# A graph attention block on one core: norm statistics and softmax sums through ScalarE's accumulator, inverse roots by Sqrt and a Newton step, the last bias inside the weights

## Chip, cores, metric

One core of a Trainium2 chip runs the whole program. The time is the device time of one execution in microseconds, a median of several runs. Engines: PE (TensorE; PEld its weight loads), DVE (VectorE), ACT (ScalarE), POOL (GpSimd), SP (SyncE), and 16 DMA engines.

## What is computed

6250 nodes with 256 features, 106250 edges sorted by their target, all in float32. A layer norm, a graph transformer layer (attention over the incoming edges of each node, 8 heads of 32, then a feed-forward of 1024), and a last linear layer, each with a residual:

```python
h = layernorm(x)
xn = layernorm(h) * g1 + b1n
q, k, v = xn @ Wq + bq, xn @ Wk + bk, xn @ Wv + bv           # (n, 8, 32)
scores = einsum('ehd,ehd->eh', q[dst], k[src] + (ef @ We + be)) * scale * ew
ex = exp(scores - segment_max(scores, dst)[dst])
out = segment_sum(ex / segment_sum(ex, dst)[dst] * v[src], dst) @ Wo + bo
h1 = h + alpha * out                                         # res0
h2 = h1 + beta * (gelu((layernorm(h1) * g2 + b2n) @ W1 + b1) @ W2 + b2)
y = x + h2                                                   # res1
return y + (layernorm(y) @ Wf.T + bf)
```

## The kernel before

It has three stages. `node_stage` (to about 240 us) normalises x, writes a table of keys and values (512 floats a node) and a table of queries and two residual terms, finds the first edge of each node, and sorts the nodes by degree into 49 windows of 128 nodes, one node per partition. `general_stage` treats nodes with more edges than a window's slots; here it has next to nothing to do. `window_stage` is what the change is about.

A window w has `CAP[w]` edge slots, the largest degree in it: 9, 11, 38, 26, 25 and then falling, 19 for windows 15 to 19, 18 to window 24, 17 to 29, 16 to 34, 15 to 38, 14 to 42, 13 to 45, 12, 12, 11. Its slots are cut into chunks of at most six (`chunk_sizes`). POOL gathers one row of the key and value table per slot and partition with one indirect DMA each (`gather`), into a ring of 54 slots; a place comes free when PE has summed it (`agg_done`).

DVE, PE and ACT run a loop over w = 0 to 53, with an order written out by hand. Loop w scores the chunks of window w+1, weighs and sums those of window w, and carries older windows through the dense layers:

- DVE: `scaled`, `masked`, `maximum`, `difference` of window w make the exponents' arguments; `attention(w-1)` takes the sums from PSUM and divides; `output(w-5)`; `chunk` (`key` adds the projected edge features, `product` multiplies by the query, `reduce` sums 32 features) for the first chunk of window w+1; `shifts`; `weigh` (values times exponentials) for the first chunk of window w; `residual1(w-3)`, `residual0(w-1)`; the other `weigh`s with `statistics` (bn_stats) between them; `moments` (bn_aggr), `denominator`, `variances`, `inverse`; the other chunks of window w+1.
- PE: `turn` and `spread` (transposes and projection of edge features, a chunk ahead of DVE), `block_out(w-3)` (second feed-forward matmul), `attention_turn`, `attention_out(w-1)`, `sums` of the first chunk, `norms_turn`, `last_layer(w-4)`, `hidden(w-2, 0)`, `sums` of the second chunk, `hidden(w-2, 1)`, the other `sums`.
- ACT: `query`, `exponent(w)`, copies out of PSUM (`efT_copy`, `attention_copy`), `masks(w+2)`, `norms`, `norms_copy`, `efT_copy` of the third chunk, `gelu(w-2, 0)` and `(w-2, 1)`, `table_back` (a one-element Exp that brings the Exp table back), and the `efT_copy` of any fourth chunk. GELU and Exp lie in different tables, so each loop has two table loads.
- POOL: gathers, the edge and node rows of a coming window (`edges`, `nodes`), and in each window once `power`, then `scatter` (a finished window's output). `power` raises variance + eps to -0.5:

```python
pool.wait_ge(veps_done, w)
nc.gpsimd.tensor_tensor(rstd[:], veps[:], half[:], ALU.pow).then_inc(rstd_done, 1)
```

`product` of a window's first chunk waits for `exponent` of the window before (`exp_done`), because exponentials and query share a PSUM bank. The bias of the last layer is a matmul of a row of ones with the bias row (line 1006).

Of the kernel before, what the change touches and what calls it, by code (L numbers as in the profile page):

```python
# [5 lines left out]
ALU = mybir.AluOpType  # L6
ACT = mybir.ActivationFunctionType
AX = mybir.AxisListType
# [699 lines left out]
def window_stage(nc, t, keep):  # L708

    with ExitStack() as ctx:  # L710
        sb, ps, sem = declare(ctx, nc)
        ident = keep["ident"]
        EDB, NDB, EWB, RSB = 3, 7, 3, 3
# [12 lines left out]
        mx, den, inv = sb("mx", [P, H]), sb("den", [P, H]), sb("inv", [P, H])  # L726

        we3, wo, wf, w1, w2, b1, bf, ones = (keep[n] for n in ("we3", "wo", "wf", "w1", "w2", "b1", "bf", "ones"))
# [7 lines left out]
        bn, mv = sb("o_bn", [P, 2, 6]), sb("o_mv", [P, 2, 2])  # L736
        veps, rstd, shift = sb("o_veps", [P, 2]), sb("o_rstd", [P, 2]), sb("o_shift", [P, 2])
        half = sb("o_half", [P, 2])
# [3 lines left out]
        out = [sb(f"o_out{i}", [P, D]) for i in range(2)]  # L742
# [13 lines left out]
        slot_made, slot_done, half_made, fill_done = sem("slot_made"), sem("slot_done"), sem("half_made"), sem("fill_done")  # L756
# [3 lines left out]
        den_done, wv_done, agg_done, att_done = sem("den_done"), sem("wv_done"), sem("agg_done"), sem("att_done")  # L760
        wo_ps, res0_done, w2_ps, res1_done = sem("wo_ps"), sem("res0_done"), sem("w2_ps"), sem("res1_done")
        stat0_done, stat1_done, veps_done = sem("stat0_done"), sem("stat1_done"), sem("m_veps_done")
        rstd_done, shift_done, norm_done = sem("m_rstd_done"), sem("m_shift_done"), sem("norm_done")
        h_ps, gelu_done, wf_ps, out_done = sem("h_ps"), sem("gelu_done"), sem("wf_ps"), sem("out_done")
        out_dma = [sem(f"out_dma{i}") for i in range(2)]
# [14 lines left out]
        for w in range(LAST):  # L780
            NORMS.append(NORMS[-1] + inside(w - 2) + inside(w - 4))

# [38 lines left out]
        def _(sp):  # L821
# [13 lines left out]
            sp.dma_start(bf[:], t["bf"].rearrange("(a n) -> a n", a=1)).then_inc(w_in, 16)  # L835
# [5 lines left out]
        def _(pool):  # L841
# [33 lines left out]
            def power(w):  # L875
                pool.wait_ge(veps_done, w)
                nc.gpsimd.tensor_tensor(rstd[:], veps[:], half[:], ALU.pow).then_inc(rstd_done, 1)

            def scatter(y):
# [3 lines left out]
                                        out[y % 2][:], None).then_inc(out_dma[y % 2], 16)  # L883
# [6 lines left out]
            nc.gpsimd.memset(half[:], -0.5).then_inc(half_made, 1)  # L890
            pool.wait_ge(half_made, 1)
            known, powered = 2, 0
            for g in range(G):
# [10 lines left out]
            for w in range(powered + 1, LAST):  # L904
                if inside(w - LAG):
                    scatter(w - LAG)
# [791 lines left out]
```

## Time and profile before

| | us |
|---|---|
| median of 3 runs | 1653.6 |
| lowest, highest run | 1643.3, 1655.3 |
| the profiled execution | 1645.6 |
| its span, first to last instruction | 1643.8 |

| engine | busy us | share of the span |
|---|---|---|
| PE | 1355.9 | 82% |
| DVE | 1364.8 | 83% |
| POOL | 1130.5 | 69% |
| ACT | 589.6 | 36% |

How to read it: a row of the timeline is one instruction or a few merged ones, with its start, its duration, its engine and line and, in brackets, how long the engine was idle before it and what ended that. Neighbouring instructions overlap a little, so the distance of two starts can be less than a duration. The issuing time of an indirect DMA on POOL (0.3 us) counts as idle, released by "issue", though POOL can do nothing else in it.

### The profile page before, as it was taken

What the parts mean: (1) busy time and instruction counts of PE and PEld (TensorE: products, weight loads), DVE (VectorE), ACT (ScalarE), POOL (GpSimd) and SP (SyncE); (2) the same over time, 40 slices, a digit from 0 to 9 for tenths busy, and PEclk for the clock granted to TensorE, in tenths of its full rate; (3) what the DMA queues carried; (4) which work ended last, traced back from release to release, by engine and by line L of the source; (5) the groups of instructions that cost most, each with busy time, mean ns of one, the idle gap of its engine ahead of it and who ended that gap; (6) DMA issues with size and microseconds to landing.
All of it is one profiled execution on the core that took longest, in us unless ns stands there. A gap on an engine that the chain in (4) does not pass through costs nothing. (4 is left out here: it accounts for less than half of the span.)

```text
span 1643.8 us, 21456 instructions
## 1 busy us (share of the span) xinstructions
PE 1355.9 (82%) x7371; PEld 1119.9 (68%) x7371; DVE 1364.8 (83%) x1799; ACT 589.6 (36%) x1353; POOL 1130.5 (69%) x1284
## 2 busy tenths in 40 slices
PE   4676873667988889888888888988988999999985
PEld 2343643556877767777777777877777787877874
DVE  4778642899999999989898989898898899888851
ACT  7732221121323323333333333333433434344442
POOL 3864347757777777777777777777777777777611
PEclk9988995778999999999999999999999999999997
DMA  5764349757777777777777777776776777676500
GB/s 179 239 226 149 145 179 310 229 162 222 220 230 217 215 221 219 216 219 215 218 218 222 211 218 212 218 223 205 218 219 205 215 219 213 208 208 205 163 7 14
DMA packets 110971, 330.78 MB, mean 201 GB/s; under 512 B 21934, under 2 KB 31151, under 8 KB 110735
## 3 DMA queue, kind: packets, MB, share of 16 engines
q0 software_dynamic: 83744, 286.48, 57.7%
q1 hardware_dynamic: 27118, 42.92, 7.3%
q8 instruction: 61, 1.00, 0.2%
q14 instruction: 48, 0.39, 0.1%
HBM read 290.79 MB, written 38.54 MB: 200 GB/s over the span
## 5 line engine op out<-in xcount | busy, mean ns | idle before, releaser
L870 POOL DMA_INDIRECT ring<-kv_table,edge x863 | 822.2, 953 | 272.8 <-issue 259.8
L944 PE MATMUL m_agg<-ring,ident 128*128 128x256 f32 x1726 | 417.7, 391 | 34.2 <-DVE ring L1238 33.9
L944 PEld LDWEIGHTS m_agg<-ring,ident 128*128 128x128 f32 x1726 | 324.3, 195 | 79.7 <-DVE ring L1238 39.6
L1176 DVE TENSOR_TENSOR ring<-ring,m_ep 128x1536 f32<-128x1536 f32 (+3 forms) x165 | 253.9, 1539 | 62.0 <-DMA ring<-kv_table,edge 58.2
L1188 DVE TENSOR_TENSOR ring<-ring,m_x 128x1536 f32<-128x1536 f32 (+3 forms) x165 | 255.5, 1549 | 15.1 <-ACT m_x L1083 4.9
L1196 DVE TENSOR_REDUCE score<-ring 128x48 f32<-128x1536 f32 (+3 forms) x165 | 255.4, 1548 | 8.9
L1238 DVE TENSOR_TENSOR ring<-ring,m_x 128x1536 f32<-128x1536 f32 (+3 forms) x158 | 240.9, 1535 | 3.6 <-ACT m_x L1083 3.6
L997 PE MATMUL m_v<-w,hT 128*128 128x256 f32 x784 | 188.5, 395 | 50.7 <-DVE o_out L1313 50.7
L934 PE MATMUL m_ep<-we,efT 99*128 99x96 f32 (+3 forms) x1184 | 169.1, 284 | 52.5 <-ACT efT L1066 38.2
L997 PEld LDWEIGHTS m_v<-w,hT 128*128 128x128 f32 x784 | 149.9, 196 | 79.7 <-DVE o_out L1313 60.0
L934 PEld LDWEIGHTS m_ep<-we,efT 99*128 99x128 f32 (+2 forms) x1184 | 154.8, 200 | 69.4 <-ACT efT L1066 52.5
L986 PEld LDWEIGHTS m_h<-normT,w 128*128 128x128 f32 x1568 | 186.1, 192 | 18.0 <-issue 15.6
L986 PE MATMUL m_h<-normT,w 128*128 128x128 f32 x1568 | 195.4, 278 | 0.0
L1119 ACT ACTIVATE hT<-m_h,b 128x128 f32<-128x128 f32 x392 | 111.7, 367 | 230.8 <-PE m_h L986 230.8
L923 PE MATMUL m_turn<-ident,edge 128*99 128x128 f32 (+2 forms) x592 | 98.9, 287 | 45.6 <-ACT normT L1109 31.5
L1066 ACT ACTIVATE efT<-m_turn 99x512 f32<-99x512 f32 (+2 forms) x165 | 90.3, 547 | 102.6 <-PE m_turn L923 102.6
L923 PEld LDWEIGHTS m_turn<-ident,edge 128*99 128x99 f32 (+2 forms) x592 | 76.5, 169 | 60.9 <-issue 25.7
L388 PE MATMUL n_pkv<-wn,xT 128*128 128x512 f32 x196 | 104.5, 659 | 14.1 <-DVE kv L476 13.8
L1109 ACT ACTIVATE normT<-m_turn 128x512 f32<-128x512 f32 (+1 forms) x51 | 29.6, 580 | 187.0 <-PE m_turn L971 187.0
L1094 ACT ACTIVATE attT<-m_turn 128x256 f32<-128x256 f32 x49 | 18.8, 383 | 196.7 <-PE m_turn L952 196.7
L476 DVE TENSOR_TENSOR kv<-n_pkv,bias 128x512 f32<-128x512 f32 x49 | 33.7, 688 | 48.1 <-PE n_pkv L388 43.9
L881 POOL DMA_INDIRECT out<-o_out,nid x49 | 51.1, 1044 | 31.4 <-DVE o_out L1313 23.6
(164 smaller groups left out, 1613.8 us busy)
## 6 DMA issues: line engine op xcount, KB each, us to landing
node_table<-nt SPq DMA_DIRECT2D x49, 384.0 KB, 3.0
ring<-kv_table,edge POOLq DMA_INDIRECT x863, 3.7
kv_table<-kv SPq DMA_DIRECT2D x49, 256.0 KB, 2.6
x<-in_x SPq DMA_DIRECT2D x7, 896.0 KB, 6.5
w<-in_W SPq DMA_DIRECT2D x2, 1024.0 KB
blk<-in_dst,blk_no POOLq DMA_INDIRECT x50, 4.0
edge<-in_edges,ptr_i POOLq DMA_INDIRECT x49, 5.0
nd<-node_table,nid POOLq DMA_INDIRECT x49, 5.1
```

The costliest lines, as they stand in the source:

```text
L388: last = pe.matmul(pkv[n % 2][:], xT[n % XTB][:, c], wn[:, c, 0:2 * D], start=c == 0, stop=c == KC - 1)
L870: pool.indirect_dma_start(ring[:, PLACE[g] + i, :], None, t["kv"][:, :], bass.IndirectOffsetOnAxis(ap=edge[v % EDB][:, s0 + i, ED + 1:ROW] ...
L923: m = pe.transpose(p_turn[0:n, j * P:(j + 1) * P], flat[:, j * TURN:j * TURN + n], ident[:])
L934: m = pe.matmul(p_ep[g % 2][:, third * DH:third * DH + cols], efT[g % 2][0:n, j], we3[0:n, j % 2, 0:cols], start=j % 2 == 0, stop=j % 2 == ...
L944: m = pe.matmul(p_agg[:, 0:D], ident[:], ring[:, PLACE[g] + i, D:2 * D], start=s0 + i == 0, stop=s0 + i == CAP[v] - 1)
L986: m = pe.matmul(p_h[part][:, i * P:(i + 1) * P], w1[:, c, f * P:(f + 1) * P], normT[:, 0, c], start=c == 0, stop=c == KC - 1)
L997: pe.matmul(p_v[:, 0:D], hT[:, f], w2[:, f], start=f == 0, stop=False)
L1119: m = nc.scalar.activation(hT[:, f], p_h[part][:, i * P:(i + 1) * P], ACT.Gelu, bias=b1[:, f:f + 1])
L1176: nc.vector.tensor_tensor(a, a, p_ep[g % 2][:, 0:k * DH].rearrange("p (k d) -> p k d", d=DH).unsqueeze(2).broadcast_to([P, k, H, DH]), ALU.add
L1188: nc.vector.tensor_tensor(a, a, p_q.unsqueeze(1).broadcast_to([P, k, D]), ALU.mult).then_inc(pr_done, 1)
L1196: nc.vector.tensor_reduce(score[v % 2][:, s0:s0 + k], heads(ring[:, PLACE[g]:PLACE[g] + k, 0:D]), AX.X, ALU.add).then_inc(red_done, 1)
L1238: nc.vector.tensor_tensor(a, a, exps(v)[:, s0:s0 + k].unsqueeze(3).broadcast_to([P, k, H, DH]), ALU.mult).then_inc(wv_done, 1)
```

## The change

- `power` and its semaphores go. ACT gets `moments(w)`: an Identity with scale -1/256 whose accumulator gives minus the mean (`centre`), a Square with that as bias whose accumulator gives the sum of squared deviations, both for res0 of window w-1 and res1 of window w-3, then a Sqrt of variance + eps. It stands behind the third `efT_copy` and ahead of the GELUs.
- DVE loses bn_stats and bn_aggr. `variances` moves ahead of `shifts`, which now makes 1/sqrt by a reciprocal of the square root and one Newton step: five dependent operations on two columns.
- Scores are negated, so that the row minimum can be the bias of the exponential. `maximum` becomes `lowest`, `difference` goes, `exponent` is one activation per head with its sum in the accumulator, and `denominator` goes.
- The bias of the last layer goes into its weights: normalised rows are copied with 1 added (`norms_copy`), `final_weights` adds (bias - column sum) / 256 to every weight, and the ones matmul goes. The first layer's bias is mended in the same way (`lnd`).
- `scatter` runs one window later in POOL's order, from three out buffers instead of two.

```diff
-            def power(w):
-                pool.wait_ge(veps_done, w)
-                nc.gpsimd.tensor_tensor(rstd[:], veps[:], half[:], ALU.pow).then_inc(rstd_done, 1)
...
-                if FIRST[powered + 3] == g:
-                    powered += 1
-                    power(powered)
-                    if inside(powered - LAG):
-                        scatter(powered - LAG)
+                if FIRST[stored + LAG + 3] == g:
+                    scatter(stored)
+                    stored += 1
...
                 for c in range(KC):
-                    pe.matmul(p_v[:, 0:D], normT[:, 1, c], wf[:, c], start=c == 0, stop=False)
-                pe.matmul(p_v[:, 0:D], ones[:], bf[:], start=False, stop=True).then_inc(wf_ps, 1)
+                    m = pe.matmul(p_v[:, 0:D], normT[:, 1, c], wf[:, c], start=c == 0, stop=c == KC - 1)
+                m.then_inc(wf_ps, 1)
...
-                act.wait_ge(soft_done, 4 * w + 4)
+                act.wait_ge(soft_done, 3 * w + 3)
+                if w:
+                    act.wait_ge(inv_done, w)
                 e = ex0[:, 0:CAP[w]] if w in wide else p_x[:, 0:CAP[w] * H].rearrange("p (s h) -> p s h", h=H)
-                nc.scalar.activation(e, score[w % 2][:, 0:CAP[w]], ACT.Exp).then_inc(exp_done, 1)
+                for h in range(H):
+                    m = nc.scalar.activation(e[:, :, h], score[w % 2][:, 0:CAP[w], h], ACT.Exp, bias=mn[:, h:h + 1],
+                                             scale=-1.0, accum_out=den[:, h:h + 1])
+                m.then_inc(exp_done, 1)
...
+            def moments(w):
+
+                if w >= 2:
+                    act.wait_ge(shift_done, shifts_before(w) + 1)
+                for n, (y, a, done) in enumerate(((w - 1, res0, res0_done), (w - 3, res1, res1_done))):
+                    if inside(y):
+                        act.wait_ge(done, y + 1)
+                        nc.scalar.activation(norm[:, n], a[y % RSB][:], ACT.Identity, scale=-1.0 / D,
+                                             accum_out=centre[:, n:n + 1]).then_inc(centred, 1)
+                act.wait_ge(centred, CENTRED[w + 1])
+                for n, (y, a) in enumerate(((w - 1, res0), (w - 3, res1))):
+                    if inside(y):
+                        nc.scalar.activation(norm[:, n], a[y % RSB][:], ACT.Square, bias=centre[:, n:n + 1],
+                                             accum_out=squares[:, n:n + 1]).then_inc(squared, 1)
+                act.wait_ge(squared, CENTRED[w + 1])
+                nc.scalar.activation(sd[:], squares[:], ACT.Sqrt, bias=eps[:], scale=1.0 / D).then_inc(sd_done, 1)
...
                 if len(todo) > 2:
                     efT_copy(todo[2])
+                if stats(w):
+                    moments(w)
                 if inside(w - 2):
                     gelu(w - 2, 0)
                     gelu(w - 2, 1)
+                if stats(w):
                     table_back()
...
             def variances(w):
-                if w in use_norm:
...
+                dve.wait_ge(squared, CENTRED[w])
+                nc.vector.tensor_scalar(veps[:], squares[:], 1.0 / D, EPS, ALU.mult, ALU.add).then_inc(veps_done, 1)
 
             def shifts(w):
 
+                n = shifts_before(w)
+                dve.wait_ge(sd_done, w - 1)
+                dve.wait_ge(veps_done, w - 1)
+                nc.vector.reciprocal(inv_sd[:], sd[:]).then_inc(rstd_done, 1)
+                dve.wait_ge(rstd_done, 4 * n + 1)
+                nc.vector.tensor_tensor(sq[:], inv_sd[:], inv_sd[:], ALU.mult).then_inc(rstd_done, 1)
+                dve.wait_ge(rstd_done, 4 * n + 2)
+                nc.vector.scalar_tensor_tensor(out=vsq[:], in0=sq[:], scalar=-0.5, in1=veps[:],
+                                               op0=ALU.mult, op1=ALU.mult).then_inc(rstd_done, 1)
+                dve.wait_ge(rstd_done, 4 * n + 3)
                 if w > 2:
                     dve.wait_ge(norm_done, NORMS[w])
...
+                nc.vector.scalar_tensor_tensor(out=rstd[:], in0=vsq[:], scalar=1.5, in1=inv_sd[:],
+                                               op0=ALU.add, op1=ALU.mult).then_inc(rstd_done, 1)
+                dve.wait_ge(rstd_done, 4 * n + 4)
+                nc.vector.tensor_tensor(shift[:], centre[:], rstd[:], ALU.mult).then_inc(shift_done, 1)
+
+            def final_weights():
+
+                dve.wait_ge(wf_sum, 1)
+                nc.vector.scalar_tensor_tensor(out=bf[:], in0=p_h[1][:, 0:D], scalar=-1.0, in1=bf[:],
+                                               op0=ALU.mult, op1=ALU.add).then_inc(wf_prep, 1)
+                dve.wait_ge(wf_prep, 1)
+                for c in range(KC):
+                    nc.vector.scalar_tensor_tensor(out=wf[:, c], in0=bf[:], scalar=1.0 / D, in1=wf[:, c],
+                                                   op0=ALU.mult, op1=ALU.add).then_inc(wf_prep, 1)
...
                     masked(w)
-                    maximum(w)
-                    difference(w)
+                    lowest(w)
...
                 if w in use_norm:
+                    variances(w)
                     shifts(w)
+                if w == 1:
+                    final_weights()
...
-                if inside(w):
-                    denominator(w)
-                if stats(w):
-                    variances(w)
                 if inside(w):
                     inverse(w)
```

## Rows read from the trace of the kernel before

**Rows 1.** Waits of DVE, 800 to 900 us: engine, line, releaser: us, times, longest

```profile
DVE ring L1176 <- DMA ring<-kv_table,edge: 6.6, 3, 4.0
```

**Rows 2.** Waits of DVE, 1400 to 1450 us, same columns

```profile
DVE att L1256 <- PE m_agg L944: 5.1, 3, 1.7
```

**Rows 3.** Timeline of POOL: start, us, engine, line, operation [idle before]

```profile
1008.18 0.95 POOL L870 DMA_INDIRECT ring<-kv_table,edge  x1 [0.30 <-issue]
1009.16 0.73 POOL L877 TENSOR_TENSOR o_rstd<-o_veps,o_half 128x2 f32<-128x2 f32 x1
1010.09 1.04 POOL L881 DMA_INDIRECT out<-o_out,nid  x1 [0.20 <-DVE o_out L1313]
```

**Rows 4.** Timeline of POOL, last waits for the ring, and the next

```profile
355.90 1.62 POOL L870 DMA_INDIRECT ring<-kv_table,edge  x1 [10.40 <-PE m_agg L944]
...
407.45 0.96 POOL L870 DMA_INDIRECT ring<-kv_table,edge  x1 [0.30 <-DVE ring L1176]
...
1546.96 0.72 POOL L877 TENSOR_TENSOR o_rstd<-o_veps,o_half 128x2 f32<-128x2 f32 x1 [2.92 <-DVE o_veps L1299]
```

**Rows 5.** Timeline of DVE: `attention` of windows 33, 34 and 45

```profile
1262.41 0.48 DVE L1256 SCALAR_TENSOR_TENSOR att<-m_agg,has,inv 128x256 f32<-128x256 f32 x1 [0.29 <-PE m_agg L944]
...
1288.77 0.48 DVE L1256 SCALAR_TENSOR_TENSOR att<-m_agg,has,inv 128x256 f32<-128x256 f32 x1 [2.84 <-PE m_agg L944]
...
1535.38 0.48 DVE L1256 SCALAR_TENSOR_TENSOR att<-m_agg,has,inv 128x256 f32<-128x256 f32 x1 [2.38 <-PE m_agg L944]
```

**Rows 6.** Timeline of PE, ACT and DVE in a late loop

```profile
1443.70 1.95 PE L986 MATMUL m_h<-normT,w 128*128 128x128 f32 x16
...
1445.69 1.14 ACT L1119 ACTIVATE hT<-m_h,b 128x128 f32<-128x128 f32 x4 [2.81 <-PE m_h L986]
...
1446.85 1.28 ACT L1124 ACT_TABLE_LOAD   x1
...
1447.99 0.48 DVE L1256 SCALAR_TENSOR_TENSOR att<-m_agg,has,inv 128x256 f32<-128x256 f32 x1 [1.68 <-PE m_agg L944]
...
1448.56 0.25 ACT L1083 ACTIVATE m_x<-score 128x112 f32<-128x112 f32 x1
...
1450.60 1.75 DVE L1188 TENSOR_TENSOR ring<-ring,m_x 128x1536 f32<-128x1536 f32 x1
...
1454.19 1.75 DVE L1238 TENSOR_TENSOR ring<-ring,m_x 128x1536 f32<-128x1536 f32 x1
...
1461.51 0.69 PE L1006 MATMUL m_v<-bf,m_ones 1*128 1x256 f32 x2
...
1462.14 2.05 PE L986 MATMUL m_h<-normT,w 128*128 128x128 f32 x16
...
1464.23 1.14 ACT L1119 ACTIVATE hT<-m_h,b 128x128 f32<-128x128 f32 x4 [1.57 <-PE m_h L986]
...
1466.19 1.95 PE L986 MATMUL m_h<-normT,w 128*128 128x128 f32 x16
```

**Rows 7.** Timeline of ACT in the first stage, `sign` with its accumulator

```profile
21.87 0.19 ACT L327 ACTIVATION_READ_ACCUMULATOR signs<-heads,thr 128x1 f32 x1
22.09 0.72 ACT L327 ACTIVATE signs<-heads,thr 128x512 f32<-128x512 f32 x1
22.72 0.19 ACT L327 ACTIVATION_READ_ACCUMULATOR signs<-heads,thr 128x1 f32 x1
22.81 0.58 ACT L336 ACTIVATE x<-x,shift,rstd 128x256 f32<-128x256 f32 x1
```

**Rows 8.** Groups by line: shapes xcount, busy us, mean ns, idle before

```profile
L1076 ACT ACTIVATE pen<-slot,pb 128x19 f32<-128x19 f32 (+17 forms) x49 | 14.6, 298 | 0.0
```

**Rows 9.** Groups by line of DVE, same columns

```profile
L1286 DVE BATCH_NORM_STATS2 o_bn<-res 128x6 f32<-128x256 f32 x49 | 20.5, 419 | 0.1
...
L1249 DVE RECIPROCAL inv<-den 128x8 f32<-128x8 f32 x49 | 10.0, 204 | 0.7
```

**Rows 10.** Timeline of DVE, `product` behind the first `exponent`

```profile
289.80 1.75 DVE L1188 TENSOR_TENSOR ring<-ring,m_x 128x1536 f32<-128x1536 f32 x1 [2.51 <-ACT m_x L1083]
```

More of the change, by code:

```diff
@@ L741, in window_stage @@
         hT = sb("hT", [P, FC, P])
-        out = [sb(f"o_out{i}", [P, D]) for i in range(2)]
+        out = [sb(f"o_out{i}", [P, D]) for i in range(OB)]
         p_turn = ps("m_turn", [P, 512])
@@ L781, in window_stage @@
             NORMS.append(NORMS[-1] + inside(w - 2) + inside(w - 4))
+        CENTRED = [0]
+        for w in range(LAST):
+            CENTRED.append(CENTRED[-1] + inside(w - 1) + inside(w - 3))
         def stats(w):
@@ L898, in _ @@
                 gather(g)
[L899 to L910 removed]
+                if FIRST[stored + LAG + 3] == g:
+                    scatter(stored)
+                    stored += 1
+            for y in range(stored, NW):
+                scatter(y)
+            for i in range(OB):
+                pool.wait_ge(out_dma[i], 16 * len(range(i, NW, OB)))
         @block.tensor
@@ L980, in hidden @@
                         pe.wait_ge(gelu_done, 2 * y - 1)
-                if part == 1 and y:
-                    pe.wait_ge(gelu_done, 2 * y)
+                if part == 1:
+                    pe.wait_ge(wf_prep, 1) if y == 0 else pe.wait_ge(gelu_done, 2 * y)
                 for i in range(FC // 2):
@@ L1072, in masks @@
                 if v >= EWB:
-                    act.wait_ge(soft_done, 4 * (v - EWB) + 2)
-                nc.scalar.activation(ews[v % EWB][:, 0:CAP[v]], edge[v % EDB][:, 0:CAP[v], ED], ACT.Copy, scale=SCALE
+                    act.wait_ge(soft_done, 3 * (v - EWB) + 2)
+                nc.scalar.activation(ews[v % EWB][:, 0:CAP[v]], edge[v % EDB][:, 0:CAP[v], ED], ACT.Copy, scale=-SCALE
                                      ).then_inc(mask_done, 1)
@@ L1239, in weigh @@
                                         ).then_inc(wv_done, 1)
-            def denominator(w):
-                nc.vector.tensor_reduce(den[:], exps(w).rearrange("p s h -> p h s"), AX.X, ALU.add
-                                        ).then_inc(den_done, 1)
             def inverse(w):
@@ L1321, in _ @@
+            nc.vector.tensor_tensor(lnd[:], lnb[:], lng[:], ALU.subtract).then_inc(lnd_done, 1)
             dve.wait_ge(b1_ps, 1)
@@ L1539, in body @@
                 act.wait_ge(mat.sem, mat.at(r, 2 * NPART + 4))
-                nc.scalar.activation(normT[:], p_turn[:, 0:D].rearrange("p (c n) -> p c n", c=KC), ACT.Copy
-                                     ).then_inc(sca.sem, 1)
+                nc.scalar.activation(normT[:], p_turn[:, 0:D].rearrange("p (c n) -> p c n", c=KC), ACT.Copy,
+                                     bias=1.0).then_inc(sca.sem, 1)
                 act.wait_ge(mat.sem, mat.at(r, 2 * NPART + 5))
@@ L1548, in body @@
                 act.wait_ge(mat.sem, mat.at(r, 2 * NPART + 7))
-                nc.scalar.activation(normT[:], p_turn[:, 0:D].rearrange("p (c n) -> p c n", c=KC), ACT.Copy
-                                     ).then_inc(sca.sem, 1)
+                nc.scalar.activation(normT[:], p_turn[:, 0:D].rearrange("p (c n) -> p c n", c=KC), ACT.Copy,
+                                     bias=1.0).then_inc(sca.sem, 1)
             rounds(act, body)
```

123 lines of the change are left out of this document (47 added, 76 removed).

## The prediction

> **What bounds the kernel now.** I read the slices of the page first: from about 400 us to 1550 us DVE and PE are near nine tenths busy and POOL at seven or eight. A busy share doesn't name the limit, so I went on to the waits, stretch by stretch. Between 800 and 900 us the only long wait of DVE is for gathered edges [rows 1]; between 1400 and 1450 it is for PE, before `attention`, and no edge is waited for [rows 2]. So there are two regimes, and the change must be priced in each.
>
> The first is GpSimd's. POOL issues one gather per edge slot, 0.95 us and 0.30 of issue, so one every 1.25 us, with no other wait between [rows 3]. Once per window stand `power` (0.73 us) and the scatter. POOL's last waits for a ring place that count are at 355.90 us (10.40 us long) and, 0.30 us long, at 407.45; the next wait worth the name is at 1546.96 [rows 4]. A window of c slots costs POOL (c + 2) issues of 1.25 us, two of them for edges and nodes, and about 2 us for `power` and scatter: 28.3 us at 19 slots, 25.8 at 17, 22.0 at 14, 20.8 at 13.
>
> The second regime is a ring through three engines. Follow it in [rows 6], the loop that weighs a window of 14 slots. PE ends the second half of `hidden` at 1445.65 (call this H); ACT runs its GELUs from 1445.69, loads the Exp table at 1446.85 and comes to `exponent` at 1448.56. DVE runs `attention` at 1447.99, `output`, `key`, `product` at 1450.60, the reduce, `shifts`, and `weigh` at 1454.19, which ends at 1455.94 (call this W). That starts PE's `sums`, and its next H is at 1468.14, 22.49 us after the last: H to W 10.3 us, W to H 12.2 us. POOL, a window ahead, needs 20.8 at 13 slots, so here it doesn't bind. From `attention` at 1262.41 (window 33) to that at 1535.38 (window 45) twelve loops take 273.0 us, 22.75 each [rows 5].
>
> **The change, part by part.** *POOL.* Without `power` the scatter follows a gather after 1.25 us, where now it is 1010.09 - 1008.18 = 1.91 us: 0.65 us saved per window. It counts only where POOL binds: after its last ring wait at 407 us and up to the gather for loop 33, which are 29 windows. 29 x 0.65 = **-18.9 us**. The later 14 or so savings (9 us) only deepen a lead. The scatter moves one window back in POOL's queue; what it waits for is long done, and a third out buffer covers DVE's wait for it: 0.
>
> *PE.* The bias matmul starts at 1461.51 and `hidden` at 1462.14 [rows 6]: without it W to H is 0.63 us shorter. It is worth that where the ring binds, and nothing before.
>
> *DVE.* Two bn_stats (0.42 us each, [rows 9]), two aggregates, `denominator` and `difference` go; started one behind the other they free 1.6 us per loop. Five small dependent operations come instead: reciprocal, square, two scalar_tensor_tensor and the shift, ahead of `weigh`, with `variances` before them. The reciprocal takes 0.20 us [rows 9], the others 0.15 to 0.19, each with a semaphore between of 0.03 to 0.12: 1.0 to 1.4 us more, I take 1.15. Where DVE itself paces this is a gain of 0.4. But the saved work lies after W, where in the late loops DVE ends in waiting for PE [rows 2], and the added work lies between `reduce` and `weigh`, on the way from H to W. So on the ring it is **+1.15 us a loop** and nothing is given back.
>
> *ACT, exponentials.* One Exp (0.25 us) becomes eight, with a read of the accumulator behind each. A small activation with a bias in SBUF takes 0.30 us [rows 8]. In `sign` of the first stage the read of the accumulator starts 0.63 us into a 0.72 us activation, and an activation that doesn't wait starts 0.09 us behind the start of the read [rows 7]; the next `sign`, which waits for its semaphore, starts 0.22 behind. So a pair costs 0.30 - 0.09 + 0.09 = 0.30 us as the lower bound (no wait between heads) and 0.42 as the upper: 2.5 to 3.35 us for eight. I take 2.5 to 2.8, as the code has no wait between heads. `product` of the next window waits for them. Where ACT comes in time, `attention`, `output` and `key` (1450.60 - 1447.99 = 2.6 us) cover that: free. In the late loops `exponent` starts at H + 2.9, so ends at H + 5.4 to 6.3, and `product` starts at H + 4.95 now: **+0.5 to +1.3 us a loop**.
>
> *ACT, moments.* Two Identity, two Square with their reads (0.40 and 0.49 a pair, 1.9 together), then a table load for Sqrt, as GELU and Exp need one each now, and the Sqrt (1.28 + 0.3): 3.5 us before the GELU load. Now the first GELUs run from 1464.23, after a wait of 1.57 us for `hidden` [rows 6], and end at W + 9.4. With 3.5 more and without that wait they end near W + 11.3, against an H at W + 12.2 - 0.63 = W + 11.5. So the second GELUs are just in time, at 15 and 14 slots; at 13 they are 0.3 us late, and with the upper prices 0.2 to 1.0 late. The cover is thin: each us beyond it is a us per loop.
>
> The table load costs 1.28 us here and nothing around it: the GELUs end at 1446.83, the load runs from 1446.85 to 1448.13, and two small activations later `exponent` starts at 1448.56. The Trainium skill (ScalarE: Activation LUTs, What ACT_TABLE_LOAD costs) gives 1.28 us and a drain of 1.38, 2.66 together, and advises to batch by table set, which speaks against a third switch per loop. By the page the moments would be 1.4 us longer; by the row they are not.
>
> *Late loops, summed.* -0.63 + 1.15 + 0.5 (to 1.3) = +1.0 to +1.9 a loop, so near 23.5 to 24.4 us against 22.5. POOL, at 20.2 (13 slots) to 22.7 (15) then, can't bind. Over the twelve loops of [rows 5] that is 12 to 23, less 3 to 4, as the first of them (26.4 us) was stretched by POOL and by a PE that came late: **+8 to +20**; I take +14. The three windows behind them have short chunks, so the exponentials lie more bare (+1.5 to 3 each): +5. The drain has no edges to hide ACT behind: moments of the last windows, Sqrt load and load back, less the bias matmul: +2. Where POOL hands over to the ring, W is later in its loop: +1.
>
> *Start.* At 289.80 DVE already waits 2.51 us for the first `exponent` [rows 10]; eight heads add 2.3. `final_weights` is three operations of 0.42 in loop 1, and `lnd` adds 0.25. With the new shift chain of loop 2 and less the saved work this is **+3.7 us**. It counts, since POOL's ring wait at 345 to 356 us ends with `sums` of window 2. The matmul of column sums lies under ACT's scaling of the weights: 0.
>
> *Sum.* -18.9 + 3.7 + 14 + 5 + 2 + 1 = +6.8 us, taken as +7. The profiled execution took 1645.6 us (span 1643.8), so 1652.6; the median of the runs, 1653.6, is 8 us above it, and on it I forecast **1660 us**.
>
> **Rivals.** *The ring closes harder on ACT.* If an accumulating activation can't start before the read is done (0.42 a pair) and the small operations take 1.4, the late loops are ACT's: W, copies, moments, loads, GELUs, load, query, exponentials, `product`, 24.4 us whatever the slots. -18.9, +20 for the twelve, +7 for the last three, +3 drain, start +5, and +3 for a stall of 0.8 in the loops up to 600 us: about +19, 1673, and to 1690 with another 1 us a loop. For it: two of ACT's terms have no row of their own, and the cover of 0.2 us. Against: the 0.09 us of [rows 7].
>
> *Faster.* POOL and DVE give all they save and the ring doesn't lengthen: the one mechanism is that ACT's exponentials end before `key` does. It decides at an eight-head time of 2.0 us or less from H + 2.9; and then the shift chain must cost under 0.5 us. The late loops then come to 22.3 (-5), the start to +1, the rest to 0: -23, 1631. For it: DVE's work as a whole shrinks. Against: what shrinks isn't between H and W, and both conditions lie beyond my lower bounds.
>
> *The third table load costs more than its row*, because ACT has to run empty in the middle of its work before it. As a mechanism here it puts one more load's worth, 1.28 us, between the Squares and the GELUs, beyond the cover: 15 late loops x 1.28 = 19 us more, 1679. The loads of [rows 6] show none of it, and they too stand between other work. The page named above would have it so.
>
> *The change changes nothing on the bound*, POOL keeping its pace: it would need the gap left by `power` to be filled by a wait for the scatter's data. Out buffers lie three deep and the scatter a window later, so it is unlikely; 1660 + 18.9 = 1679.
>
> **How the numbers follow.** The forecast, within about 1% of before (what a measurement of this kernel can tell from none): 0.50. ACT's ring: 0.25. The costlier load 0.04, POOL keeping its pace 0.04: both slower. Faster: 0.17. Faster by over 1% 0.17, within 1% 0.50, slower by over 1% 0.33. The range runs from 1638, where about 0.14 of the faster case lies below, to 1680, past which lies the far end of ACT's ring (0.06). The likeliest case alone spans 1648 to 1669 by the two ends of the late loops and of the start.
>
> **What would show it.** Steady POOL: gather to scatter 1.25 us and no `power`; loops at 19 slots 27.7 us and at 17 slots 25.2. `attention` of window 33 at 1247 us, about 15 earlier; that of window 45 at about 1534, no longer earlier. Late loops 23.4 to 24.4 us, with DVE's wait at `product` for ACT in place of that at `attention` for PE. A pair of Exp and read at 0.30 or 0.42 decides between forecast and first rival. Moments with the Sqrt load 3.5 us. I am wrong if the loops of 15 slots stay at 22.9 or less, or if the loops of 17 to 19 slots, too, wait for ACT.

## The result and the profile after

| | before | after |
|---|---|---|
| median of 20 runs each, us | 1649.8 | 1645.7 |
| lowest, highest run | 1643.3, 1655.3 | 1641.0, 1649.3 |
| two profiled executions | 1645.6, 1647.4 | 1647.9, 1646.1 |
| PE busy, of the first profile | 1355.9 | 1336.6 |
| DVE | 1364.8 | 1332.4 |
| POOL | 1130.5 | 1083.9 |
| ACT | 589.6 | 877.1 |

The ratio is 0.997 with an interval of 0.996 to 0.998: 4 us faster, where 7 slower was forecast. Inside the 1% and inside the range, but of the other sign. I profiled both kernels a second time, because a difference of this size can't be read from one pair. Time by stage (each row from the starts of `attention`; POOL's first fetch of edges to the window stage's start):

| stage, us | before | after | difference of means | forecast |
|---|---|---|---|---|
| up to the first fetch of edges | 244.4, 242.1 | 241.0, 242.4 | -1.6 | 0 |
| to attention 3 | 177.6, 183.2 | 180.3, 179.8 | -0.3 | +3.7 |
| attention 3 to 33 | 840.3, 839.6 | 818.5, 817.2 | -22.1 | -18.9 |
| attention 33 to 45 | 273.0, 272.2 | 284.7, 283.1 | +11.3 | +14 |
| attention 45 to 48 | 56.4, 56.4 | 65.9, 65.9 | +9.5 | +5 |
| attention 48 to the end | 52.0, 52.2 | 55.8, 55.9 | +3.7 | +2 |
| sum (and +1 for the handover) | | | +0.5 | +6.8 |

From attention 3 on the rows repeat within 2 us from one execution to the next. The first two don't: the first lies anywhere from 240.3 to 244.4 us in the thirteen profiles of this case, so its -1.6 is no effect of the change, and the second moves by 5.5 us in one and the same kernel.

*The middle.* POOL's timeline after, to be held against [rows 3]. Columns: start us, duration us, engine, line, operation, tiles; in brackets the idle time before it and its releaser.

```profile
1013.11 0.95 POOL L877 DMA_INDIRECT ring<-kv_table,edge  x1 [0.30 <-issue]
1014.36 0.95 POOL L877 DMA_INDIRECT ring<-kv_table,edge  x1 [0.30 <-issue]
1015.61 0.99 POOL L884 DMA_INDIRECT out<-o_out,nid  x1 [0.30 <-issue]
1016.90 0.97 POOL L877 DMA_INDIRECT ring<-kv_table,edge  x1 [0.30 <-PE m_agg L940]
```

Gather to scatter is 1.25 us and `power` is gone, as forecast. Attention 8 to 33 takes 16.8 us less, 0.67 a loop against the 0.65 of the working. The other 5.3 lie in the five loops before them, where five times 0.65 would be 3.3. POOL fetches edges every 27.6 us in windows of 19 slots and every 25.1 in those of 17, near the 27.7 and 25.2 forecast. The loops themselves don't keep that step: counted from `attention` to `attention` they take 26.5 to 29.7 us at 19 slots and 24.0 to 27.2 at 17.

*The late loop.* Timeline of the kernel after, the loop that weighs a window of 14 slots, to be held against [rows 6]. Same columns.

```profile
1430.22 0.48 DVE L1275 SCALAR_TENSOR_TENSOR att<-m_agg,has,inv 128x256 f32<-128x256 f32 x1 [2.35 <-PE m_agg L940]
...
1430.79 0.27 ACT L1088 ACTIVATE m_x<-score,mn 128x14 f32<-128x14 f32 x1
...
1431.00 0.18 ACT L1088 ACTIVATION_READ_ACCUMULATOR m_x<-score,mn 128x1 f32 x1
...
1431.09 0.27 ACT L1088 ACTIVATE m_x<-score,mn 128x14 f32<-128x14 f32 x1
...
1433.11 0.19 ACT L1088 ACTIVATION_READ_ACCUMULATOR m_x<-score,mn 128x1 f32 x1
...
1433.38 1.75 DVE L1215 TENSOR_TENSOR ring<-ring,m_x 128x1536 f32<-128x1536 f32 x1 [0.69 <-ACT m_x L1088]
...
1436.91 0.20 DVE L1295 TENSOR_SCALAR o_veps<-squares 128x2 f32<-128x2 f32 x1
...
1437.21 0.17 DVE L1302 RECIPROCAL o_inv_sd<-o_sd 128x2 f32<-128x2 f32 x1
...
1438.00 0.16 DVE L1314 TENSOR_TENSOR o_shift<-centre,o_rstd 128x2 f32<-128x2 f32 x1
1438.08 1.75 DVE L1261 TENSOR_TENSOR ring<-ring,m_x 128x1536 f32<-128x1536 f32 x1
...
1439.88 4.53 PE L940 MATMUL m_agg<-ring,ident 128*128 128x256 f32 x12 [2.20 <-DVE ring L1261]
...
1446.81 0.41 ACT L1140 ACTIVATE norm<-res 128x256 f32<-128x256 f32 x1
...
1448.84 1.28 ACT L1148 ACT_TABLE_LOAD   x1
...
1450.14 0.30 ACT L1148 ACTIVATE o_sd<-squares,eps 128x2 f32<-128x2 f32 x1
1450.45 1.28 ACT L1126 ACT_TABLE_LOAD   x1
...
1450.92 1.95 PE L982 MATMUL m_h<-normT,w 128*128 128x128 f32 x16
...
1451.75 2.31 ACT L1126 ACTIVATE hT<-m_h,b 128x128 f32<-128x128 f32 x8
```

Read it term by term. A pair of Exp and read repeats after 0.30 us; eight of them end at 1433.30, 2.5 us after the first start. `product` waits 0.69 us for them. From `veps` to the start of `weigh` DVE is 1438.08 - 1436.91 = 1.17 us in the shift chain. Moments, load and Sqrt last from 1446.81 to 1450.45, 3.6 us, and the GELU load ends before the matmuls of the second half do: all eight GELUs run in one go and end at 1454.06, 1.19 us after H = 1450.92 + 1.95 = 1452.87, as before.

What the forecast does not have is in the row of `sums`: twelve matmuls take 4.53 us. The same twelve take 2.86 in most loops. The stretches of the profile (busy us of each engine with its count, then the granted clock) say why:

```profile
1430.00:1436.00 6.00, 5.31 (x31) 4.53 (x29) 4.99 (x5) 4.16 (x23) 4.48 (x6) 1.00 0.81 257
1436.00:1439.88 3.88, 1.68 (x11) 1.41 (x10) 3.64 (x9) 1.66 (x4) 2.96 (x4) 1.00 0.58 178
1439.88:1444.40 4.52, 4.52 (x14) 3.71 (x15) 4.49 (x7) 0.00 (x0) 3.33 (x4) 0.62 0.69 199
```

PE waits 2.20 us for `weigh`, and behind that wait its granted clock averages 0.62 of 2.4 GHz, so for a large part of it the engine runs at the 1.2 GHz level. Between 420 and 1540 us a profile has some 90 groups of twelve such matmuls. Of them 10 and 11 are slow (over 4.2 us) after, and 5 and 4 before, each of them the first of its window. Of the waits ahead of these first groups, 12 and 11 are longer than 2 us after, and 2 and 1 before. Not each of them is followed by a slow group: after, 8 of the 12 and 8 of the 11 are. In loop 36 a wait of 2.38 us stands ahead of 4.39 us in the first profile of the kernel after and ahead of 2.86 in the second. The last wait of this loop, `attention` for PE, is then 4.84 us.

So DVE's long wait stays where it was, as the waits of DVE from 1400 to 1450 us show (total, times, longest), in place of [rows 2]:

```profile
DVE att L1275 <- PE m_agg L940: 4.7, 2, 2.4
DVE ring L1215 <- ACT m_x L1088: 1.4, 2, 0.7
```

and POOL, between 1300 and 1500 us, waits for DVE before it fetches a window's edges, so it is not the limit there:

```profile
POOL edge L856 <- DVE ring L1203: 25.2, 5, 8.8
```

### The profile page after: what moved, and what is told of

Its sections match the earlier page's. It is cut to its first block and busy times, and to the rows that moved or that the text cites. A ratio compares the mean times of both kernels' runs of the same rounds, so it can differ in the third digit from the quotient of the medians.

```text
span 1646.1 us, 22414 instructions
## 1 busy us (share of the span) xinstructions
PE 1336.6 (81%) x7277; PEld 1124.7 (68%) x7277; DVE 1332.4 (81%) x1715; ACT 877.1 (53%) x2586; POOL 1083.9 (66%) x1232
## 5 line engine op out<-in xcount | busy, mean ns | idle before, releaser
L940 PE MATMUL m_agg<-ring,ident 128*128 128x256 f32 x1726 | 433.2, 402 | 71.9 <-DVE ring L1261 71.9
L940 PEld LDWEIGHTS m_agg<-ring,ident 128*128 128x128 f32 x1726 | 335.1, 202 | 123.1 <-DVE ring L1261 79.0
L1215 DVE TENSOR_TENSOR ring<-ring,m_x 128x1536 f32<-128x1536 f32 (+3 forms) x165 | 255.5, 1549 | 30.2 <-ACT m_x L1088 22.1
L1261 DVE TENSOR_TENSOR ring<-ring,m_x 128x1536 f32<-128x1536 f32 (+3 forms) x158 | 238.1, 1540 | 5.1 <-ACT m_x L1088 4.8
L982 PEld LDWEIGHTS m_h<-normT,w 128*128 128x128 f32 x1568 | 190.0, 192 | 4.9
L982 PE MATMUL m_h<-normT,w 128*128 128x128 f32 x1568 | 190.5, 275 | 0.0
L1088 ACT ACTIVATE m_x<-score,mn 128x19 f32<-128x19 f32 (+16 forms) x384 | 105.3, 274 | 18.7 <-DVE mn L1252 18.7
L1275 DVE SCALAR_TENSOR_TENSOR att<-m_agg,has,inv 128x256 f32<-128x256 f32 x49 | 23.6, 481 | 69.8 <-PE m_agg L940 66.4
```

What stands on the lines that cost most here:

```text
L940: m = pe.matmul(p_agg[:, 0:D], ident[:], ring[:, PLACE[g] + i, D:2 * D], start=s0 + i == 0, stop=s0 + i == CAP[v] - 1)
L982: m = pe.matmul(p_h[part][:, i * P:(i + 1) * P], w1[:, c, f * P:(f + 1) * P], normT[:, 0, c], start=c == 0, stop=c == KC - 1)
L1088: m = nc.scalar.activation(e[:, :, h], score[w % 2][:, 0:CAP[w], h], ACT.Exp, bias=mn[:, h:h + 1], scale=-1.0, accum_out=den[:, h:h + 1])
L1215: nc.vector.tensor_tensor(a, a, p_q.unsqueeze(1).broadcast_to([P, k, D]), ALU.mult).then_inc(pr_done, 1)
L1261: nc.vector.tensor_tensor(a, a, exps(v)[:, s0:s0 + k].unsqueeze(3).broadcast_to([P, k, H, DH]), ALU.mult).then_inc(wv_done, 1)
```

## The experiments

All are edits of the kernel after, timed beside the kernel before on the same chip. In these sets the median of the kernel before is 1648.2 to 1650.2 us, so a difference of 2 us between two edits says little. "Middle" is attention 3 to 33, "late" attention 33 to 45.

### The two kernels once more

> The kernel before, unchanged, for a second profiled execution. The profile on which the forecast stood took 1645.6 us, the median of its runs 1649 to 1650. Theory that this profile caught PE at a high clock: this one takes 1648 to 1655 us, with more loops in which PE's sums run at the lower clock (4.4 us for 12 matmuls, not 2.86) or a first stage that ends later. Rival: the difference is spread evenly.

> The changed kernel, unchanged, for a second profiled execution. Its first one took about what its median is. If the first stage's end moves by 3 us between executions of one kernel (240.96 and 244.44 us in the two profiles so far), it may lie elsewhere here; window 33's `attention`, counted from the first edge gather, should lie at 998 to 1002 us.

Measured: 1647.4 and 1646.1 us, with the stages of the table above. The first lies under the 1648 to 1655 expected, has no more slow `sums` than the first profile, and its first stage ends earlier: a high clock in the first profile is not what the two show. Window 33's `attention` of the kernel after comes 997.0 us behind the first fetch of edges, 1 us ahead of what was expected. The row that moves is one gather, at the end of POOL's wait for a ring place ([rows 4] has that of the first profile: 1.62 us at 355.90). From the second profile of before and the first of after, POOL's timeline:

```profile
353.27 7.24 POOL L870 DMA_INDIRECT ring<-kv_table,edge  x1 [10.40 <-PE m_agg L944]
```

```profile
355.50 1.30 POOL L877 DMA_INDIRECT ring<-kv_table,edge  x1 [14.67 <-PE m_agg L940]
```

7.24 instead of 1.62 us is 5.6 us more, about the 5.5 us by which that execution comes later to attention 3. In the other twelve profiles of this case this gather takes 1.28 to 1.85 us. The start's own delay is there, though. The first `product` waits

```profile
290.31 1.75 DVE L1215 TENSOR_TENSOR ring<-ring,m_x 128x1536 f32<-128x1536 f32 x1 [5.00 <-ACT m_x L1088]
```

5.00 us where [rows 10] has 2.51: 2.5 more, 2.3 forecast.

### The shift chain taken off the way to `weigh`

```diff
                 if inside(w):
                     scaled(w)
                     masked(w)
                     lowest(w)
+                if w in use_norm:
+                    variances(w)
+                    shifts(w)
                 if inside(w - 1):
                     attention(w - 1)
...
-                if w in use_norm:
-                    variances(w)
-                    shifts(w)
```

> The changed kernel with `variances` and `shifts` moved ahead of `attention(w-1)` in DVE's order (last_layer then waits for out_done too, which is long set). The late loops show DVE idle 2.3 to 4.8 us before `attention` and the chain of small operations (1.17 us) between `reduce` and `weigh`. Ring theory (the late loops are a ring from `hidden` over `exponent`, `product`, `weigh`, `sums`): 1.2 us less in each of the 15 late loops and a little in the drain, so 14 to 20 us less than the changed kernel, ratio to before 0.985 to 0.989. Rival (ACT alone paces the late loops): no more than 3 us less, ratio 0.995 or above.

Measured: 1623.3 us, ratio 0.984 (0.981 to 0.986), 22.4 less than after, more than the 14 to 20 expected. Late loops 267.1 us (-16.8 against the mean of the two), the last three windows 62.0 (-3.8), the middle -2.8. The chain is 1.17 us long, which in twelve loops is 14. The rest fits a second effect: PE's wait is shorter and its clock stays up. Timeline of this kernel, PE's `sums` of the window of 14 slots shown above:

```profile
1423.67 2.86 PE L940 MATMUL m_agg<-ring,ident 128*128 128x256 f32 x12 [1.02 <-DVE ring L1263]
```

Two slow `sums` are left of ten, counted as above.

### One exponential for all heads

```diff
-                for h in range(H):
-                    m = nc.scalar.activation(e[:, :, h], score[w % 2][:, 0:CAP[w], h], ACT.Exp, bias=mn[:, h:h + 1],
-                                             scale=-1.0, accum_out=den[:, h:h + 1])
-                m.then_inc(exp_done, 1)
+                nc.scalar.activation(e, score[w % 2][:, 0:CAP[w]], ACT.Exp).then_inc(exp_done, 1)
```

with `difference` and `denominator` back on DVE.

> The changed kernel with one Exp for all heads again, `difference` and `denominator` back on DVE. Ring theory: `product` no longer waits for ACT (0.69 us in a late loop), so late loops 0.5 to 0.7 us shorter, 8 to 10 us in all; in the loops where DVE paces (to about 600 us) DVE has 0.5 us more a loop, +3; the start is 2.3 us shorter. Sum 6 to 10 us less than the changed kernel, ratio to before 0.991 to 0.993. Rival (the heads pay, because DVE's work is what counts): 0.5 us more a loop everywhere, ratio 1.005 or above.

Measured: 1627.7 us, ratio 0.986 (0.983 to 0.988), 18.0 less: about twice what I expected. Late 273.7 (-10.3, 0.85 a loop where the visible wait at `product` is 0.69), the last three 58.5 (-7.3, 2.4 a window), middle -1.8. Three slow `sums`. The head by head form costs more than its wait shows. That each late us at `product` also lengthens PE's wait, and costs clock, fits the fewer slow `sums`, but no run separates it.

### A power on POOL again, its result unread

```diff
+                if FIRST[powered + 3] == g:
+                    powered += 1
+                    if powered > 1:
+                        pool.wait_ge(pw_done, powered + 1)
+                    power()
```

> The changed kernel with POOL's pow of two columns back in its old place, its result unused. Theory that POOL paces the middle: 0.65 us more in each of about 29 windows, 17 to 20 us more than the changed kernel, ratio to before 1.007 to 1.010, less what the longer late lead takes back (a few us). Rival (DVE paces the middle and POOL's saving was worth nothing): within 3 us of the changed kernel.

Measured: 1667.3 us, ratio 1.010 (1.006 to 1.014), 21.6 more than after, a little above the 17 to 20 expected. The middle is 838.8, which is before's time:

```profile
1030.64 0.73 POOL L884 TENSOR_TENSOR pw<-base,o_half 128x2 f32<-128x2 f32 x1
1031.56 1.05 POOL L888 DMA_INDIRECT out<-o_out,nid  x1 [0.19 <-issue]
```

That settles the middle: 21 of its 22 us come back with POOL's `power`. It also says what the rest of the change was worth: without that gain the kernel takes 1667, 1% more than before.

### The bias matmul again, on zeros

```diff
-                    m = pe.matmul(p_v[:, 0:D], normT[:, 1, c], wf[:, c], start=c == 0, stop=c == KC - 1)
-                m.then_inc(wf_ps, 1)
+                    pe.matmul(p_v[:, 0:D], normT[:, 1, c], wf[:, c], start=c == 0, stop=False)
+                pe.matmul(p_v[:, 0:D], ones[0:1, :], nil[:], start=False, stop=True).then_inc(wf_ps, 1)
```

> The changed kernel with the one-row bias matmul back behind `last_layer`, on a row of zeros. Ring theory: 0.63 us more from W to `hidden` in each of the 15 late loops and in the drain, 8 to 12 us more than the changed kernel, ratio to before 1.002 to 1.005, unless ACT's moments cover it: then the matmul lies beside them and less than 3 us are seen.

Measured: 1658.2 us, ratio 1.006 (1.004 to 1.008), 12.5 more, just above the 8 to 12 expected. Late 292.3 (+8.4, 0.70 a loop; 0.63 in the working), middle +1.9. By stage I find only 8 of the 12.5 us; the profiled execution took 1654.9, 3.3 below its kernel's median. PE's timeline has the pair of passes that comes back:

```profile
1453.90 0.69 PE L1005 MATMUL m_v<-nil,m_ones 1*128 1x256 f32 x2
```

### Shift chain first and one exponential

Both edits above in one.

> The changed kernel with both edits: the chain of small operations ahead of `attention`, and one Exp for all heads with `difference` and `denominator`. Ring theory: both act between `hidden` and `weigh`, so the late loops lose both until POOL paces them (21.4 us at 14 slots, 22.7 at 15): 7 to 16 us less than the shift edit alone, 1607 to 1616 us, ratio to before 0.975 to 0.981. Rival (each edit only removed the same wait): within 3 us of the shift edit alone, 0.982 to 0.985.

Measured: 1609.4 us, ratio 0.977 (0.975 to 0.979). This beats both kernels, by 40 and 36 us. Late 261.2, the last three 55.6. DVE's waits between 1300 and 1500 us are 6.1 us for PE now, where the kernel after has 22.4 (eight each), and POOL's only long one is gone:

```profile
DVE att L1281 <- PE m_agg L941: 6.1, 8, 1.2
...
POOL edge L857 <- DVE ring L1201: 1.1, 1, 1.1
```

The late loops take 21.6 us at 14 slots; POOL needs (14 + 3) x 1.25 = 21.3. So the ring is no longer than POOL's own step there. It isn't gone: the 6.1 us of waits for PE are left, and at 13 slots the loops take 21.2 us where POOL needs 20.0.

### The statistics back on DVE

```diff
-                        nc.scalar.activation(norm[:, n], a[y % RSB][:], ACT.Identity, scale=-1.0 / D,
-                                             accum_out=centre[:, n:n + 1]).then_inc(centred, 1)
...
+                nc.scalar.activation(sd[:], mv[:, :, 1], ACT.Sqrt, bias=eps[:]).then_inc(sd_done, 1)
...
+                nc.vector.bn_stats(bn[:, 0], res0[y % RSB][:]).then_inc(stat0_done, 1)
...
+                nc.vector.bn_aggr(mv[:, 0], bn[:, 0]).then_inc(stat0_done, 1)
```

> The changed kernel with bn_stats and bn_aggr back on DVE, Sqrt and Newton step kept. ACT loses 1.9 us of work per loop ahead of the GELUs, DVE gains 0.85 us behind W. Theory that ACT's moments are covered: the second GELUs still wait for PE, late loops within 0.3 us, 3 us more from the DVE-paced loops: 0 to +5 us against the changed kernel, ratio to before 0.997 to 1.000. Rival (ACT's load paces the late loops): 0.5 to 1 us less in each, 8 to 15 us in all, ratio 0.988 to 0.992.

Measured: 1643.2 us, ratio 0.997 (0.996 to 0.998), 2.5 less than after, where 0 to 5 more was expected. The ratio and its interval are those of the kernel after, so this shows no difference of the whole. Late is 284.2 against 283.9: ACT's moments cost the late loops nothing, the thin cover held. ACT's timeline of this kernel:

```profile
1448.33 1.28 ACT L1141 ACT_TABLE_LOAD   x1
1449.63 0.30 ACT L1141 ACTIVATE o_sd<-o_mv,eps 128x2 f32<-128x2 f32 x1
1449.94 1.28 ACT L1127 ACT_TABLE_LOAD   x1
1451.24 1.14 ACT L1127 ACTIVATE hT<-m_h,b 128x128 f32<-128x128 f32 x4
1454.32 1.14 ACT L1127 ACTIVATE hT<-m_h,b 128x128 f32<-128x128 f32 x4 [1.93 <-PE m_h L983]
```

Here the first GELUs come earlier, and then ACT waits 1.93 us for PE's second half. That wait is what the moments fill in the kernel after.

### Filling PE's wait

```diff
+                if 28 <= w < NW:
+                    for i in range(3):
+                        pe.matmul(p_h[1][:, 0:D], ident[:], w2[:, i], start=True, stop=True)
```

ahead of the wait for the first `sums`; nothing reads the result.

> The changed kernel, with three matmuls of 128x256 that nothing reads, on PE ahead of `sums` of the first chunk in loops 28 to 48, where PE now waits 1.2 to 2.5 us for `weigh`. They take about 1.2 us, so fit in the wait. Theory that these waits let PE's granted clock fall: the slow `sums` (4.4 us for 12 matmuls, not 2.86) of loops 36, 42 and 44 go, 1.5 us each, 3 to 6 us less than the changed kernel, ratio to before 0.993 to 0.996. Rival (the slow ones come whatever PE does before): same time or, with the matmuls in the way of short waits, up to 3 us more.

Measured: 1637.1 us, ratio 0.992 (0.990 to 0.994): 8.6 us less with more work on PE, where 3 to 6 was expected. Loops 36, 42 and 44 take 24.1, 23.3 and 23.1 us where they took 25.6, 25.0 and 24.7 (24.1, 25.0 and 24.7 in the second profile of the kernel after). From 1050 to 1540 us no slow `sums` is left, of 6 and 4; ahead of loop 28, where nothing was filled, 6 stay. The `sums` of the same window, 42, in the timeline, and in the stretches with the granted clock:

```profile
1430.63 1.49 PE L1040 MATMUL m_h<-w,ident 128*128 128x256 f32 x6
1432.97 2.86 PE L940 MATMUL m_agg<-ring,ident 128*128 128x256 f32 x12 [0.85 <-DVE ring L1264]
```

```profile
1432.97:1435.83 2.86, 2.86 (x14) 2.50 (x15) 2.86 (x5) 0.00 (x0) 2.25 (x3) 1.00 0.70 192
```

Nothing but the idle time ahead of them was changed, and the clock is 1.00 and the time 2.86 us. As the same wait isn't always followed by a fall, one loop proves nothing; that the fill is what gains rests on the six runs of it, all below the twenty of the kernel after. That is the term I had not priced.

### Both edits with the statistics on DVE

> The version with both edits, and bn_stats and bn_aggr on DVE as in the kernel before: only the root (Sqrt and Newton step, ahead of `attention`), the bias in the weights and the scatter's place differ from before. Theory (POOL's pow and the bias matmul are all that was worth moving): DVE has 0.85 us more work a loop than in the version with both edits, hidden behind POOL from 600 to 1240 us and behind PE later, so 0 to +5 us, 1609 to 1615 us, ratio 0.977 to 0.980. Rival (ACT's sums are what relieves DVE): 8 us or more slower than with both edits, ratio 0.982 or above.

Measured: 1645.3 us, ratio 0.998 (0.996 to 0.999): 36 more than with ACT's sums, where I had expected 0 to 5. My theory fell and its rival, that ACT's sums relieve DVE, held. The loss is all in the middle, 853.6 us against 817.2. The late loops take 264.2, 3.0 more, and what follows them 3.9 less. Waits of DVE from 420 to 1200 us, first of this kernel, then of the kernel after:

```profile
DVE res L1282 <- PE m_h L959: 22.1, 22, 1.9
DVE res L1289 <- PE m_v L996: 0.5, 2, 0.3
DVE att L1274 <- issue: 0.3, 1, 0.3
```

```profile
DVE ring L1203 <- DMA ring<-kv_table,edge: 15.9, 16, 3.0
DVE att L1275 <- PE m_agg L940: 13.7, 13, 1.9
```

No wait for gathered edges is left: POOL no longer paces the middle, DVE does. But 22.1 us of waiting is in it, 22 times for PE at `residual0`, a wait that no kernel with the chain behind the first chunk has to this extent.

The trace says more of these 22 waits: each stands behind a stretch in which PE's granted clock is at its lower level, and there are just 22 such stretches from 420 to 1200 us. PE waits for DVE's `output` before `block_out`, then runs it at the lower clock, and `attention_out` behind it comes late. Timelines of such a loop and, in the last row, of one without a fall; then the granted clock:

```profile
992.56 5.40 PE L995 MATMUL m_v<-w,hT 128*128 128x256 f32 x16 [2.67 <-DVE o_out L1352]
...
1000.82 0.42 DVE L1282 TENSOR_TENSOR res<-m_h,nd 128x256 f32<-128x256 f32 x1 [0.91 <-PE m_h L959]
...
1072.83 3.72 PE L995 MATMUL m_v<-w,hT 128*128 128x256 f32 x16 [1.72 <-DVE o_out L1352]
```

```profile
992.56:997.96 5.40, 5.40 (x17) 4.54 (x18) 5.16 (x4) 0.00 (x0) 4.18 (x5) 0.68 0.74 222
```

Sixteen matmuls take 5.40 us at a clock of 0.68 where they take 3.72 in the other. The version with both edits has 12 waits at `residual0` and 12 such stretches, the kernel after 1 and 8. So here PE's idle time costs clock in the middle too. No run filled this wait, so what it costs by itself isn't shown.

### One exponential and the statistics on DVE, chain at its old place

> The changed kernel with one Exp for all heads (and DVE's difference and denominator back), with bn_stats and bn_aggr on DVE in place of ACT's moments, and with the shift chain at its place of the changed kernel, behind the first chunk. The kernel with only the one Exp took 1627.7 us, with 30 loops from attention 3 to attention 33 in 816.1 us; with one Exp, the chain ahead of attention and bn_stats on DVE these loops took 853.6 us. Theory: of those 37 us some 20 are the residual's wait for PE that the chain ahead of attention makes (0.9 us in 22 loops), the rest is DVE's own load of 1 to 2 us more a loop. Then here the 30 loops take about 834 us, the kernel about 1645 us, and the wait of the residual for PE is small. Rival 1: it is all DVE's load, the wait only shows it: 850 us and 1660. Rival 2: it is all the place of the chain: 818 us and 1630.

Measured: 1634.3 us, ratio 0.992 (0.989 to 0.995). The middle is 825.9 us, against 816.1 with ACT's sums. So DVE's work by itself costs 10 us of the middle here, and some 26 of the 36 above come only with the chain ahead of `attention`. The granted clock from 420 to 1200 us goes with it: 0.94 with the chain ahead, 0.98 here, where 8 stretches at the lower level are left of 22. The wait of `residual0` for PE, from 420 to 1200 us, is gone:

```profile
DVE res L1280 <- PE m_h L959: 1.3, 2, 0.9
```

I had expected 834; it is between that and the rival that blamed the place alone (818), and the one that blamed DVE's load alone (850) is out. The stretch from 600 to 1150 us, of this kernel and of the one with one exponential and ACT's sums (third busy time: DVE):

```profile
600.00:1150.00 550.00, 476.73 (x2828) 421.57 (x2827) 529.84 (x684) 233.28 (x498) 416.56 (x439) 0.98 0.75 223
```

```profile
600.00:1150.00 550.00, 480.58 (x2848) 424.66 (x2847) 519.83 (x613) 272.62 (x662) 416.56 (x439) 0.98 0.75 223
```

DVE goes from 519.8 to 529.8 of 550 us: nearly full. What ACT takes over of the statistics is worth nothing where eight exponentials have already relieved DVE of `difference` and `denominator` (the statistics back on DVE, above), and where they have not, 6.6 us of the kernel with the chain at its old place and 36 with the chain ahead: then DVE is the next to bind.

## Why the prediction was wrong

The direction failed. The two regimes held, and most of the mechanisms; what failed is the sizes of terms in the sum, and the step from one profile to the runs. 1660 was forecast and 1645.7 measured, 14.3 less. Of these 3.8 are the base: the median of the three runs of before (1653.6) lies that much above the median of twenty. The other 10.5 are the change, +7 forecast (6.4 after rounding to 1660) and -4.1 measured. By the profiles the change is +0.5, so 6.3 belong to the terms of the sum, and about 4 to the step that carried the profiles over to the medians. In the terms, the change came out lower than forecast at the start (4.0), in the middle (3.2), in the twelve late loops (2.7), in the first stage (1.6) and at the handover (1.0, which has no row of its own), and higher in the last three windows (4.5) and in the drain (1.7).

- *Sum, the step from one profile to the runs.* The error was to treat the 8 us between the profiled execution and the median of three runs as a constant, to be added again. An execution of before varies by 12 us. One place of that is known now, the gather of 1.3 to 7.2 us at the end of the ring wait. That long gathers make before's median higher than after's would fit, but two profiles each can't show it. PE's clock is the other candidate: of the 17 executions of before in the first set of edits, the five fastest (1642.3 to 1645.3 us) have a mean granted clock of 0.938 to 0.942, the five slowest (1653.6 to 1655.2) one of 0.932 to 0.936. Why the medians lie 4.1 apart and the profiles don't stays open.
- *Start*, +3.7: the size was right at the first `product` (+2.5 for 2.3) but at attention 3 the means differ by -0.3. The one long gather of before is in that: without its 5.6 us the means differ by +2.5, and the change by the profiles is +3.3 rather than +0.5. Yet the kernels with the shift chain ahead and with `power` again, which start with the same exponentials, need 177.7 and 177.5 us for this stage, like before. The size of this term stays open.
- *POOL*, -18.9: mechanism right (middle with a `power` back: +21). Over attention 8 to 33 the 0.65 us a loop is 0.67. It was 22.1 in all, since the five wide windows gave 5.3 rather than 3.3.
- *Late loops*, +14: it was 11.3. The single terms hold. From H (1425.93 + 1.95 = 1427.88 in this profile) to W (1439.83) it is 11.95 us, and the working has 10.3 + 1.15 + 0.5 = 11.95. From W to H it is 13.04, and less the 1.67 us of the slow `sums` 11.37, for 11.6. The regular loops of 15 and 14 slots take 23.3 to 23.8 us, the low end of the forecast. But three of the twelve are 25.6, 25.0 and 24.7, about 4.5 us in all (in the second profile two, about 3.3), from PE's clock, which stood in no term. So the working's own part came to about 7, half of what I took; the clock filled up the rest by chance.
- *The last three windows*, +5: it was 9.5, the loss that was sized furthest too small. The exponentials are worth 7.3 there (2.4 a window, at the upper part of my 1.5 to 3), the chain 3.8, and filling PE's wait gives 2.3 back; these overlap, as both edits together give 10.3.
- *Drain*, +2: 3.7, and with the statistics on DVE 1.0 (53.1 us): moments and Sqrt load have no cover there, as the step says, but cost more.
- *What would show it.* Gather to scatter at 1.25, the pair at 0.30 and the moments with load at 3.6 us (3.5 forecast) came as written. The loops of 15 slots lie at 23.3 us and above, so that sign of being wrong stayed away. Attention 33 is at 1239.8 us, 22.7 earlier and not 15; attention 45 at 1524.5, 10.9 earlier and not level. That DVE's wait would move from `attention` to `product` was wrong: from 1300 to 1500 us it waits 22.4 us at the one and 5.8 at the other. I had let ACT's lateness take the place of PE's; as the loop above reads, they add, since a late `product` makes `sums` late too.

Of the rivals, ACT's ring (a pair at 0.42) is out by the 0.30. POOL keeping its pace is out by the 1.25 us from gather to scatter and by the 21 us that a `power` brings back. The faster case named the wrong conditions: the exponentials do not end before `key` does and the chain costs 1.17, and still the kernel is 0.3% faster. The costlier load is out: three loads a loop take 1.28 us each, and the next activation starts 0.02 us behind them (1450.45 + 1.28 = 1451.73, GELU at 1451.75). The Trainium skill (ScalarE: Activation LUTs, What ACT_TABLE_LOAD costs) adds a drain of 1.38 us to each; the rows show none, and the measurement decides.

## What to carry to other kernels

A gain on the engine that paces the middle and a loss on the ring that paces the end nearly cancel in a sum: ask for each added operation whether it can stand off the ring. Here moving five tiny operations by a few lines and keeping one exponential instead of eight turned -0.3% into -2.3%. And a forecast of under half a per cent needs two profiles of the kernel before and a base from many runs; from one of each, neither its size nor its sign can be carried over.

## What I had not expected of the hardware

- PE's wait can cost twice. After a wait of 2.20 us for DVE the granted clock of the next 4.5 us was 0.62, and twelve matmuls took 4.53 us rather than 2.86; with that wait cut to 0.85 us by three unread matmuls the clock was 1.00. With such matmuls in 21 loops the kernel was 8.6 us faster. It isn't each wait: of 12 and 11 over 2 us, 8 and 8 were followed by a slow group.
- Eight exponentials of 14 columns with eight reads of the accumulator take 2.5 us, 0.30 a pair, against 0.25 us for one exponential of all heads.
- One and the same gather, the first after a long wait, took 1.28 to 1.85 us in twelve profiles and 7.24 in one.
